# Graph network on one core: edges by two queues, shorter conversions ahead of the counting loop, TensorE products on ones, first operands by VectorE

**Profiler page.** The page is one execution under the profiler, slowest core; times in us unless marked ns, Lnnn a source line. Parts: engine busy times, 40 slices in busy tenths (PEclk is TensorE's granted clock), DMA queues, the critical chain, the costliest instruction groups (busy, mean ns, idle before and its releaser), DMA issues.

```text
span 867.9 us, 15892 instructions
## 1 busy us (share of the span) xinstructions
PE 800.6 (92%) x5197; PEld 559.4 (64%) x5197; DVE 457.3 (53%) x1449; ACT 216.7 (25%) x320; POOL 65.8 (8%) x106
## 2 busy tenths in 40 slices
PE   4876788887999999999999999999999899999996
PEld 2443344444564555547455557998998898999996
DVE  6999999998722122223122112376867676243222
ACT  1799999853200110101000000111111111000000
POOL 2000000002000000000000000203122311011000
PEclk9999999999999999999999999999999999999999
DMA  7200000001000000140100024112111432133110
GB/s 162 60 2 1 0 2 1 1 6 18 25 25 6 24 24 24 53 95 1 30 24 9 16 77 95 31 31 79 48 55 48 119 77 61 36 78 96 38 34 24
DMA packets 38127, 35.51 MB, mean 41 GB/s; under 512 B 4021, under 2 KB 37990, under 8 KB 38065
## 3 DMA queue, kind: packets, MB, share of 16 engines
q1 hardware_dynamic: 38065, 34.72, 15.9%
HBM read 19.77 MB, written 14.46 MB: 39 GB/s over the span
## 4 chain that ended last, share of the span: by engine, by line
PE 68%; DVE 23%; issue 4%; ACT 3%; POOL 1%; SPq 0%; DVEq 0%; DMA 0%; ACTq 0%; POOLq 0%
PE P L1187 29%; PE P L1197 26%; DVE SX L815 13%; PE P L1260 4%; DVE lohot L812 4%; PE P L1314 3%; ACT AT L631 2%; PE P L1243 2%; PE P L1162 1%; DVE SX L1057 1%; PE P L1124 1%; DVE B L1051 1%; PE P L1302 1%; DVE SX L986 1%; DVE SX L1061 1%
## 5 line engine op out<-in xcount | busy, mean ns | idle before, releaser
L1197 PE MATMUL P<-SX,AT 125*125 125x256 f16 x2500 | 280.0, 273 | 1.1 <-DVE SX L986 1.1
L1197 PEld LDWEIGHTS P<-SX,AT 125*125 (+1 forms) x2500 | 275.4, 137 | 2.7 <-issue 1.4
L1187 PE MATMUL P<-AT,SX 125*128 (+2 forms) x1400 | 269.8, 352 | 2.1 <-DVE SX L853 2.1
L1187 PEld LDWEIGHTS P<-AT,SX 125*128 125x128 f16 x1400 | 127.5, 97 | 137.2 <-issue 2.5
L1162 PE MATMUL P<-SX,lohot 128*128 128x500 f16 x548 | 148.1, 399 | 37.4 <-DVE SX L815 19.2
L815 DVE TENSOR_SCALAR SX<-SX 128x500 f16<-128x500 f16 x548 | 148.8, 346 | 1.2 <-PE P L1162 0.9
L1162 PEld LDWEIGHTS P<-SX,lohot 128*128 128x128 f16 x548 | 76.4, 145 | 108.4 <-issue 90.0
L918 DVE SCALAR_TENSOR_TENSOR SX<-P,tabs,SX 125x256 f16<-125x256 f32 (+1 forms) x50 | 20.9, 477 | 129.3 <-ACT SX L661 129.3
L631 ACT ACTIVATE AT<-P 128x1000 f16<-128x1000 f32 x79 | 78.2, 990 | 32.1 <-PE P L1162 32.0
L661 ACT ACTIVATE SX<-P,tabs 125x256 f16<-125x256 f32 (+1 forms) x50 | 19.7, 474 | 243.5 <-PE P L1260 243.5
L636 ACT ACTIVATE P<-zero 128x1000 f32<-128x1000 f32 x75 | 75.5, 1007 | 6.9
(11 more groups left out here) (145 smaller groups left out, 375.4 us busy)
## 6 DMA issues: line engine op xcount, KB each, us to landing
SX<-xparts SPq DMA_DIRECT2D x15, 448.0 KB
SX<-in_x SPq DMA_DIRECT2D x12, 448.0 KB
xparts<-SX SPq DMA_DIRECT2D x10, 448.0 KB
base<-SX SPq DMA_DIRECT2D x25, 112.0 KB
SX<-base SPq DMA_DIRECT2D x6, 448.0 KB
out<-SX SPq DMA_DIRECT2D x12, 224.0 KB
xparts<-SX SPq DMA_DIRECT2D x23, 112.0 KB
SX<-xparts SPq DMA_DIRECT2D x15, 52.0 KB
```

The costliest lines, as they stand in the source:

```text
L1187: last = pe.matmul(P[:, 2 * (k % 2) + h, 0:nt * TR], lhs, rhs, start=first and u == 0 and a == 0, stop=final and u == n - 1 and a == 1)
L1197: last = pe.matmul(P[0:TR, bank + j // 2, (j % 2) * D:(j % 2 + 1) * D], lhs, rhs, start=first and u == 0 and a == 0 and j % 2 == 0, stop=f ...
```

**Old kernel.**

| | us |
|---|---|
| median of 3 runs | 871.02 (870.34 to 873.27) |
| the profiled execution | 869.89 |
| its span in the profile | 867.9 |
| TensorE matmul (PE) busy | 800.6 (92%) |
| VectorE (DVE) busy | 457.3 (53%) |
| ScalarE (ACT) busy | 216.7 (25%) |
| GpSimd (POOL) busy | 65.8 (8%) |
| chain that ended last: PE, DVE, ACT | 68%, 23%, 3% of the span |
| L1162, the 548 loop products | 148.1 busy, 399 ns mean |
| L815, the one-hots of the loop | 148.8 busy, 346 ns mean |

**Task.**

```python
def gcn(x, W, b):                       # three of these, relu between
    xw = x @ W
    deg = segment_sum(ones, dst) + 1.0
    dinv = rsqrt(deg)
    msg = xw[src] * (dinv[src] * dinv[dst])[:, None]
    return segment_sum(msg, dst) + (dinv * dinv)[:, None] * xw + b

x = layernorm(x + gcn(relu(gcn(relu(gcn(x, W1, b1)), W2, b2)), W3, b3))

h_sparse = keep_top_32_of_each_row(x @ W_neigh)
neigh = segment_sum(h_sparse[src], dst) / max(in_degree, 1)[:, None]
x = layernorm(x + x @ W_self + neigh)
```

**Change tried.** The source edges go by ScalarE's queue and the target edges by SyncE's, three transfers each; the first transfer of each waits for nothing. The four small transfers that brought the last target of the previous group are gone: a product with a shifted identity (`ahead`) gives the last windows of the previous groups (`PREV`). The windows of the targets (`wd16`) and the source tiles (`hi16`) are rounded by writing to float16 with 1536 added, where float16 has a step of one, so that the separate rounding pass goes; ScalarE makes `hi16` and `lows`. The window of each step comes from a second product with `begun` (`hops16`) and a copy by ScalarE (`win16`), instead of group number plus window. TensorE runs 40 products of 128 columns on ones from the start, and 8 more behind the window counts. In the loop the degrees are taken of 4 tiles instead of 23, the other 19 behind the loop; VectorE makes both halves of the first three operands by itself, ScalarE begins with the fourth.

```diff
-POWERS = ((1, 3), (3, 8), (8, 24))
+WHOLE = 1536.0
+AHEAD = (40, 8)
+POWERS = ((1, 5), (5, 10), (10, 24))
+FIRST = 3
...
+    def load_edges(eng, q, a, landed):
+        full = 128 * (GK - 1)
+        eng.dma_start(ints[:, q, 0:(GK - 1) * GE].rearrange("p (k e) -> p k e", e=GE),
+                      a[0:full * GE].rearrange("(k p e) -> p k e", p=128, e=GE)).then_inc(landed, 16)
+        eng.wait_ge(s_dc, 1)
+        eng.dma_start(ints[0:GL - 1, q, (GK - 1) * GE:],
+                      a[full * GE:(NG - 1) * GE].rearrange("(g e) -> g e", e=GE)).then_inc(landed, 16)
+        eng.dma_start(ints[GL - 1:GL, q, (GK - 1) * GE:(GK - 1) * GE + ELAST],
+                      a[GE * (NG - 1):E].rearrange("(g e) -> g e", g=1)).then_inc(landed, 16)
...
@@ SyncE @@
-            sp.wait_ge(s_dc, 1)
-            full = 128 * (GK - 1)
-            for q, a in ((0, src), (1, dst)):
...
-            last = dst[0:(NG - 1) * GE].rearrange("(g e) -> g e", e=GE)[:, GE - 1:GE]
-            sp.dma_start(lastd[1:128, 0:1], last[0:127, :], allow_slow_non_contiguous=True).then_inc(s_prev, 16)
-            for k in range(1, GK):
-                n = min(128, NG - 128 * k)
-                sp.dma_start(lastd[0:n, k:k + 1], last[128 * k - 1:128 * k - 1 + n, :],
-                             allow_slow_non_contiguous=True).then_inc(s_prev, 16)
+            load_edges(sp, 1, dst, s_dst)
...
@@ ScalarE @@
+            load_edges(act, 0, src, s_src)
+            act.wait_ge(s_src, 16 * 3)
+            act.activation(hi16, ints[:, 0, :], ACT.Copy, bias=WHOLE - (TR - 1) / (2.0 * TR), scale=1.0 / TR
+                           ).then_inc(s_hi, 1)
+            act.wait_ge(s_hi, 1)
+            act.activation(lows, hi16, ACT.Copy, bias=WHOLE * TR, scale=-float(TR)).then_inc(s_lows, 1)
             for p in range(PIECES):
                 act.wait_ge(s_path, p + 1)
                 act.activation(path16[:, p * PS:(p + 1) * PS], P[:, CB[p], 0:PS], ACT.Copy).then_inc(s_p16, 1)
+            for p in range(PIECES):
+                act.wait_ge(s_path, PIECES + p + 1)
+                act.activation(win16[:, p * PS:(p + 1) * PS], P[:, HB2[p], 0:PS], ACT.Copy).then_inc(s_w16, 1)
...
             for n, t in enumerate(ORDER):
+                if n < FIRST:
+                    continue
...
@@ VectorE, constants @@
+            dve.tensor_scalar(hops16[:, 0:1], m2, -1.0, None, ALU.mult)
+            link(dve.tensor_copy(hops16[:, 1:2], places[:, 0:1]))
+            link(dve.memset(hops16[0:1, 0:1], WHOLE + HW - 1))
-            dve.wait_ge(s_edges, 16 * 6)
-            dve.wait_ge(s_prev, 16 * GK)
+            dve.wait_ge(s_dst, 16 * 3)
...
@@ VectorE, conversions @@
-            scaled = ((wd, dsti, WIN), (hi, srci, TR))
-            for a, b, size in scaled:
-                last = dve.tensor_scalar(a, b, (size - 1) / 2, 1.0 / size, ALU.subtract, ALU.mult)
-            link(last)
-            for a, b, size in scaled:
-                last = dve.tensor_scalar(a, a, ROUND, ROUND, ALU.add, ALU.subtract)
-            link(last)
+            link(dve.tensor_scalar(wd16, dsti, 1.0 / WIN, WHOLE - (WIN - 1) / (2.0 * WIN), ALU.mult, ALU.add))
+            dve.tensor_tensor(gend, windows, gidx, ALU.add)
+            link(dve.scalar_tensor_tensor(dm, wd16, -float(WIN), dsti, ALU.mult, ALU.add))
...
-            dve.tensor_tensor(q16[:, 2, :, :], wd.rearrange("p (k e) -> p k e", e=GE),
-                              gidx.unsqueeze(2).broadcast_to([128, GK, GE]), ALU.add)
-            dve.scalar_tensor_tensor(lo16, hi, -float(TR), srci, ALU.mult, ALU.add)
-            link(dve.scalar_tensor_tensor(dm, wd, -float(WIN), dsti, ALU.mult, ALU.add))
-            dve.scalar_tensor_tensor(key16, hi, float(WIN), dm, ALU.mult, ALU.add)
+            dve.wait_ge(s_hi, 1)
+            dve.scalar_tensor_tensor(key16, hi16, float(WIN), dm, ALU.mult, ALU.add)
+            dve.wait_ge(s_lows, 1)
+            dve.tensor_tensor(lo16, lows, srci, ALU.add)
+            dve.wait_ge(s_prev, 1)
+            b, c = PREV
+            link(dve.scalar_tensor_tensor(gprev, P[:, b, c:c + GK], -1.0, gidx, ALU.add, ALU.add))
...
@@ VectorE, behind the loop @@
             dve.wait_ge(s_dcol, 1)
-            dve.tensor_scalar(deg[:, 1:NT - 1], P[0:TR, DB, 1:NT - 1], 1.0, None, ALU.add).then_inc(s_degc, 1)
+            c = POWERS[0][1]
+            dve.tensor_scalar(deg[:, 1:c], P[0:TR, DB, 1:c], 1.0, None, ALU.add).then_inc(s_degc, 1)
...
+            dve.wait_ge(s_xl, PER * NXG)
+            dve.wait_ge(s_pow, 1)
             for n, t in enumerate(ORDER):
+                if n == 1:
+                    dve.wait_ge(s_dcol, 2)
+                    dve.tensor_scalar(deg[:, c:NT - 1], P[0:TR, DB + 1, c:NT - 1], 1.0, None,
+                                      ALU.add).then_inc(s_degc, 1)
...
-                dve.wait_ge(s_xh, n + 1)
+                if n < FIRST:
+                    link(dve.tensor_scalar(Xt[0:TR, t, 0, :], Xf[0:TR, raw_slot(t), :], dinv[:, t:t + 1], None,
+                                           ALU.mult))
+                else:
+                    dve.wait_ge(s_xh, n - FIRST + 1)
...
@@ TensorE @@
+            def run_ahead(n):
+                for _ in range(n):
+                    pe.matmul(P[:, 3, 0:128], one16[:, :], one16[:, :], start=True, stop=True)
+            pe.wait_ge(s_dc, 2)
+            run_ahead(AHEAD[0])
+            pe.wait_ge(s_lasts, 1)
+            pe.wait_ge(s_pc, 2)
+            b, c = PREV
+            pe.matmul(P[:, b, c:c + GK], ahead[:, 0, :], last2[:, 1:GK + 1], start=True, stop=False)
+            pe.matmul(P[:, b, c:c + GK], ahead[:, 1, :], last2[:, 0:GK], start=False, stop=True).then_inc(s_prev, 1)
             pe.wait_ge(s_win, 1)
...
+            run_ahead(AHEAD[1])
             pe.wait_ge(s_begun, 1)
...
+            for p in range(PIECES):
+                for q in range(2):
+                    last = pe.matmul(P[:, HB2[p], 0:PS], hops16[:, q:q + 1].broadcast_to([HW, 128]),
+                                     begun[:, q, p * PS:(p + 1) * PS], start=q == 0, stop=q == 1)
+                last.then_inc(s_path, 1)
...
             for p in range(PIECES):
                 pe.wait_ge(s_hot, p + 1)
+                pe.wait_ge(s_w16, PIECES)
...
                 if s == DEGREES:
                     pe.wait_ge(s_done, HW - 3)
-                    degrees(0)
+                    for i in range(2):
+                        pe.wait_ge(s_sums[i], 16 * 3 * len(SUMS[i]))
+                    degrees(DB, range(*POWERS[0]))
...
+            degrees(DB + 1, range(POWERS[0][1], NT - 1))
             pe.wait_ge(s_done, HW - 2)
             pe.wait_ge(s_loops, 1)
```

More of the change, by code:

```diff
@@ L209, in gnn @@
     ints = scratch(2 * GX, I32).rearrange("p (q e) -> p q e", q=2)
-    lastd = scratch(GK, I32)
-    hi = scratch(GX)
-    wd = scratch(GX)
+    lows = scratch(GX)
     dm = scratch(GX)
-    last2 = scratch(2 * GK).rearrange("p (q k) -> p q k", q=2)
+    last2 = scratch(GK + 1)
+    ahead = scratch(2 * 128).rearrange("p (q n) -> p q n", q=2)
     gend, gprev, gidx, away = scratch(GK), scratch(GK), scratch(GK), scratch(GK)
@@ L222, in gnn @@
     front16 = scratch(GK, F16)
-    iota_s, iota_h, path16 = scratch(NS, F16), scratch(NW + 2, F16), scratch(NS, F16)
+    hi16 = scratch(GX, F16)
+    iota_s, iota_h = scratch(NS, F16), scratch(NW + 2, F16)
+    path16, win16 = scratch(NS, F16), scratch(NS, F16)
     begun = scratch(2 * NS, F16)[0:HW, :].rearrange("p (q s) -> p q s", q=2)
-    jumps, banks16 = scratch(2, F16)[0:HW, :], scratch(2, F16)[0:HW, :]
+    jumps, banks16, hops16 = (scratch(2, F16)[0:HW, :] for _ in range(3))
     signs16 = scratch(2, F16)
@@ L231, in gnn @@
     Pf = P.rearrange("p b c -> p (b c)")
-    KB, LB, WB, CB = (4, 7), (5, 0), (6, 1), (0, 1)
+    KB, LB, WB, CB, HB2 = (4, 7), (5, 0), (6, 1), (0, 1), (6, 7)
     ROW, COL = ((2, 96), (3, 0)), 480
-    ENDS, GATES = (2, 0), (3, 280)
+    ENDS, GATES, PREV = (2, 0), (3, 280), (5, 0)
     DB = (NW - 8) % BANKS
-    s_edges = sem("edges_loaded")
-    s_prev = sem("previous_dst_loaded")
+    s_dst = sem("targets_loaded")
+    s_src = sem("sources_loaded")
+    s_lasts = sem("last_windows_ready")
+    s_prev = sem("previous_windows_ready")
+    s_hi = sem("source_tiles_ready")
+    s_lows = sem("source_tile_starts_ready")
+    s_w16 = sem("windows_of_steps_copied")
     s_w1 = sem("w1_loaded")
@@ L550, in _ @@
             pool.sem_inc(s_pc, 1)
+            link(pool.memset(ahead[:, :, :], 0.0))
+            for q, base in ((0, 1), (1, -127)):
+                last = pool.affine_select(out=ahead[:, q, :], in_=ahead[:, q, :], compare_op=ALU.not_equal, fill=1.0,
+                                          base=base, pattern=[[-1, 128]], channel_multiplier=1)
+            link(last)
+            pool.sem_inc(s_pc, 1)
             link(pool.iota(iota_key, pattern=[[1, KEYS]], base=1, channel_multiplier=0,
@@ L559, in _ @@
             pool.sem_inc(s_pc, 1)
-            for a, b in POWERS:
-                pool.wait_ge(s_degc, 1)
```

(51 more changed lines are left out.)

**Estimate beforehand.** The prediction took the chain of waits to bound the kernel, with VectorE pacing the loop. 3.6 + 2.9 + 1.2 = 7.7 us with the upper clock, 4.8 without; weighted, 6.6 off 871.0: 864.4 us, range 861.5 to 868.2.

**Outcome.** The edit saved 0.55% of the run time.

| | before | after |
|---|---|---|
| median, us | 872.02 (870.34 to 873.27, 4 runs) | 867.20 (866.49 to 867.70, 4 runs) |
| ratio, 95% interval | | 0.9945 (0.9924 to 0.9967) |
| profiled execution, us | 869.89 | 867.7 |
| its span | 867.9 | 865.6 |
| loop's first product starts at | 24.97 | 24.11 |

The kernel is 4.8 us faster by the medians of four executions each; the interval of the ratio allows 2.9 to 6.6. The two traces show 2.3 us of it: 0.86 at the loop's start, another 1.03 at the hand-over from the loop to the first aggregation (213.24 - 211.35 = 1.89 in all), 0.4 behind it. Where the rest comes from is a question for the experiments.

What follows compares the result with a forecast made beforehand.

Steps and rivals of the forecast that it cites:

- the new start: From kernel start to the loop's first product: 3.6 us gained, plus 2.9 us if the upper clock comes.
- The hand-over: From loop to first aggregation: fewer degree columns inside, no wait for ScalarE's last eviction; aggregation about 1.2 us earlier.
- The edges' earlier landing: At the start: three transfers per queue let VectorE start on edges near 4.6 instead of 6.86, about 2.2 us.
- the silent one behind it: At the start, unstated: the chain behind the edges moves along with them, so the full 2.2 us counts.
- an earlier start carries through the loop: In the loop: VectorE sets the pace, so time gained before it is kept; no size of its own.
- Shorter conversions: Ahead of the loop: 1.0 us by uncovering the wait behind ScalarE's path copy, 0.4 ahead of the window starts.
- its opposite case: Edges land near 6.5, lower clock stays, second window product cancels conversions; only hand-over left, 869.8 us; no separate chance.
- The clock for the 24 products: TensorE before and at loop start: products on ones bring 2.4 GHz, 1.9 plus 1.0 us, chance 0.6.
- 4.8 us without the upper clock: Whole kernel: total gain if TensorE stays at 1.2 GHz, start 3.6 and hand-over 1.2 us.

**Why the forecast's range held and its parts did not.**

The main cause of the measured gain (4.8 us, 3.7 in a second measurement with more executions) is the hand-over from the counting loop to the first aggregation. Put alone on the kernel before, it gave 2.3 us (ratio 0.9973, interval 0.9964 to 0.9982). The rest is the new start, which moved the loop by 0.86 us in the traces where 3.6 to 6.5 were forecast, and the two don't simply add. With the new start and the old hand-over the kernel took 873.03 us, 2.0 more than the kernel before (871.01, ratio 1.0021, interval 1.0012 to 1.0029) and 5.7 more than the changed kernel: the new start by itself made the kernel slower.

**The hand-over.** The forecast said 1.2 us, by 4 instead of 23 degree columns inside the loop and by first operands that don't wait for ScalarE. In the traces the first aggregation starts 1.03 us earlier than the loop's start explains, and 1.14 with the hand-over alone (213.24 - 211.95, less the 0.15 by which its loop started earlier). So the size holds, but not the weights: the fewer columns were counted at 1.28 less 0.25 us (by the forecast's own rate four cost 0.22), and the loop's last product ends only 0.23 us earlier than the loop's start explains. The other 0.80 is the way of the first operand, which no longer leads through ScalarE's copy of the last windows and the high half that ScalarE made. No run separates the two parts.

What the forecast missed is a second gain of the same edit, about 1 us in the medians. TensorE used to stand still for 2.10 us ahead of the aggregation; now 19 degree columns fill most of it, and 0.26 us is left. In the profiled execution of the kernel before the old wait left the granted clock at 1.00, and 48 products of 500 columns took 10.32 us. With the old hand-over and the new start, the profiled execution shows the clock falling to 0.50 in a wait of the same 2.10 us, and the 48 products took 13.10 us, 2.78 more. With 30 products on ones in that wait they took 10.32 again at the same start (211.98 against 211.96 us), and the median went from 873.03 to 871.00 us. So such a wait can cost the clock, and work in it can keep the clock; each is shown by one trace.

That the kernel before loses its clock at this very wait in its slower executions is inferred, and not shown: no trace holds such an execution. For it speaks that its executions at mean granted clocks of 0.994, 0.992 and 0.990 have medians of 870.7, 871.2 and 872.6 us, while with the hand-over alone 10 of 11 executions were at 0.994 or more. The fall seen behind the wait lowers the mean of an execution by 0.004 (the granted clock falls short of 1.00 by 3.4 us in all from 210 to 218 us, of a span of 870), the step from 0.994 to 0.990. The step to 0.992 is half of that, and the traces show other falls that could make it: the clock is at 0.57 from 80 to 84 us, inside the loop, in the changed kernel and with the hand-over alone, but at 1.00 in the trace of the kernel before. A mean tells how much clock was missing, not where.

The Trainium skill, page "TensorE: Matmul & The Clock Gate", section "What's actually happening", says that a throttled clock is the default state and that activity releases it. The fall to 0.50 in a wait of 2.10 us goes the way the page says. But a wait of that length left the clock at 1.00 in the kernel before, and work without a gap didn't bring the upper level ahead of the loop: with GpSimd's patterns moved, TensorE was busy from 1.67 to 20.3 us but for 0.1 us, and all its products of 128 columns and more kept the lower pace.

**The edges' earlier landing.** Forecast: VectorE starts on the edges 2.2 us earlier. It did, by 2.18 us (4.73 against 6.91). (The forecast read the transfer that it waited for before as the seventh small one; it is the eighth and last. That changes nothing in the sum.) The step that failed is the silent one behind it, that the rest of the chain would move along. The next instructions, rounding steps of 4 elements per partition, took 0.48 and 1.93 us instead of 0.17 each, and gave back 2.07 of the 2.18 us. They had moved to where GpSimd writes the two index patterns of the loop, and each ended within 0.05 us of a pattern's end. With the patterns moved behind VectorE's work the two took 0.17 us each, the 24 gathering products started 1.91 us earlier and the loop 1.54, and the median went from 867.35 to 865.65 us. Of the 1.54 us 1.52 reached the first aggregation, so that the forecast's step that an earlier start carries through the loop held. How much is lost depends on where VectorE stands when a pattern begins: with the same start code and the old hand-over it stood one instruction further, and the loop started at 23.59 instead of 24.11 us.

The Trainium skill, page "SBUF — State Buffer", section "Who interferes with whom", says that VectorE in a two-port mode and GpSimd share a pair of memory ports, and that whoever comes first keeps them for a whole instruction. By that rule a VectorE instruction in such a mode waits for the end of a pattern that began before it, however short it is itself, which is what the trace shows (patterns end at 5.19 and 7.14 us, the instructions at 5.21 and 7.18). That the two roundings run in such a mode is not shown here; instructions of one element per partition took 0.14 and 0.15 us beside the same patterns in the kernel before. That the two would meet could have been foreseen from the trace of before: the long pattern ran from 4.03 to 5.92 us there, in VectorE's wait for the edges, and the change both ended that wait and put 1.2 us of new work for GpSimd ahead of the pattern.

**Shorter conversions.** Forecast: 1.0 us, by uncovering ScalarE's copy of the path, and 0.4 ahead of it. Ahead of it, VectorE began on the window starts 0.35 us earlier (9.93 against 10.28): the 0.11 that is left of the edges' earlier landing and 0.24 of the shorter conversions. The one-hots of the first half of the steps, which wait for both the conversions and ScalarE's copy of the path, started 1.2 us earlier in all (12.41 against 13.62), which is the 0.35 and another 0.86 for the uncovered wait. But the 24 products started only 0.84 us earlier (15.29 against 16.13), as the program has the second window product, 0.92 us at the lower clock, and the row sums on TensorE ahead of them. TensorE had 1.35 us of idle time there before and none after. The forecast had named this product only in its opposite case, where it takes back what the conversions gave; 0.37 of the 1.21 us was lost this way.

**The clock for the 24 products.** Forecast: 2.9 us with a chance of 0.6. They took 6.95 us before and after, 0.29 each, and the first nine of the loop 3.98. The 40 products on ones did see the upper level (11 products in half a microsecond at 5.0 us), but TensorE then waited 1.58 us, the granted clock was 0.50 from the tenth microsecond on and came back at 29. In other executions the 40 all ran at the lower pace and took 4.45 us. The wait alone is not the reason, as the run with GpSimd's patterns moved shows: there TensorE worked on behind the 40, and the 24 took 6.95 us again. Nor would the clock have halved them for sure: at the lower level four products of 276 columns (the second window product) took 0.92 us, 0.23 each, so that 0.06 us of each 0.29 isn't the pace of its columns; by that estimate the upper level gives back 2.8 of the 6.95 us, not 3.5. Without any products on ones the kernel took 866.58 us against 867.35 with them: this part of the change is worth nothing where it stands.

**The sum.** The forecast was 864.4 us, and 867.20 was measured, inside its range of 861.5 to 868.2 but near its upper end. 4.8 us without the upper clock was in the forecast as one of its cases, and 4.8 us was measured against a kernel before at 872.02; from the 871.0 that the forecast counted from it is 3.8. That it comes so close is luck, a coincidence of terms: the start gave about a quarter of its 3.6, and the hand-over alone twice its 1.2.

**What stays open.** With the new start, the old hand-over and the clock held by products on ones, the kernel took 871.00 us, 3.65 more than the changed kernel, while its first aggregation starts only 0.67 us later (211.98 against 211.31). Its profiled execution was its fastest, 869.2 us, and doesn't hold the rest. It lost time in the transfers of the degree sums, which stood on its chain for 3.1 us at the end of the loop; whether the slower executions lose more there or their clock elsewhere wasn't tried. Why the products ahead of the loop keep the lower pace while TensorE is busy stays open too. And where the kernel before loses its clock in its slower executions needs a trace of one.

**What to carry to other kernels.**

When a chain of work is moved earlier, lay the new time against the other engines' timelines: a GpSimd pattern that was hidden in a wait cost 2.07 us once VectorE's work of 0.17 us ran into it. A wait of TensorE can cost more than its length when the clock falls in it (2.78 us behind a wait of 2.10): fill such waits with work that has to be done anyway (19 degree columns), right up to the products that need the speed. Products on ones at the start of the kernel brought nothing measurable here, and the pace stayed at the lower level even where no gap followed them. And when executions of one kernel differ by 2 or 3 us, list their mean granted clocks beside the times before explaining a difference of that size from one profile; but look in a trace where the clock was down, as 0.982 and 0.994 went with the same time in the changed kernel.

**What the runs showed of the hardware that was not expected.**

- A VectorE rounding of 4 float32 elements per partition took 1.93 us beside a GpSimd pattern of 1000 float16 elements (1.89 us), 0.17 without it; one of int32 input took 0.48 beside a pattern of 0.56. Instructions of one element per partition took 0.14 to 0.15 us beside the same patterns.
- A wait of TensorE of the same length, 2.10 us, left the granted clock at 1.00 in one kernel's profiled execution and took it to 0.50 in another's; there it came back in the sixth microsecond of dense products, and 48 of them took 13.10 instead of 10.32 us.
- 40 products of 128 columns from 1.67 us on took 4.03 us in one execution, with the last at the upper pace, and 4.45 in others, all at the lower. Where TensorE worked on behind them with no gap above 0.1 us up to 20.3 us, its products of 128 columns and more kept the lower pace all the way.
